# Transformer tower on eight cores: another order of loads and another form of the tokenizer's first product

**Profiler page.** The page is one execution under the profiler, slowest core; times in us unless marked ns, Lnnn a source line. Parts: engine busy times, 40 slices in busy tenths (PEclk is TensorE's granted clock), DMA queues, the critical chain, the costliest instruction groups (busy, mean ns, idle before and its releaser), DMA issues.

```text
span 150.8 us, 2130 instructions; the slowest of 8 cores (146.4 to 150.8 us)
## 1 busy us (share of the span) xinstructions
PE 133.8 (89%) x778; PEld 80.2 (53%) x778; DVE 72.4 (48%) x201; ACT 48.3 (32%) x126; POOL 32.8 (22%) x48
## 2 busy tenths in 40 slices
PE   5598897999899999896599897989999999999990
PEld 4254563536634665575378664434564565464350
DVE  0001653500574104498712667864467939945603
ACT  3001441352473341211220226245431832641320
POOL 8210200100100001246300490060014303501701
PEclk9999999999999999999956999999999999999998
DMA  4899999999999999999976000010001001000000
GB/s 114 157 289 337 323 348 328 341 342 341 337 289 294 347 335 356 341 299 349 339 168 147 26 0 0 14 49 0 0 0 52 11 2 49 10 0 4 0 0 20
DMA packets 7243, 25.47 MB, mean 169 GB/s; under 512 B 1317, under 2 KB 2425, under 8 KB 5881
## 3 DMA queue, kind: packets, MB, share of 16 engines
q1 hardware_dynamic: 6800, 25.11, 52.6%
q10 hardware_dynamic: 434, 0.24, 0.8%
HBM read 24.61 MB, written 0.07 MB: 164 GB/s over the span
## 4 chain that ended last, share of the span: by engine, by line
PE 59%; DVE 16%; issue 8%; DMA 6%; POOL 4%; SPq 3%; ACT 2%; POOLq 0%; DVEq 0%; ACTq 0%
PE f_bank L509 7%; PE a_bank L509 6%; PE a_bank L674 5%; PE f_bank L860 5%; DMA w<-in_weights 4%; PE f_bank L877 3%; PE a_bank L548 2%; SPq L426 2%; POOL rstd L438 2%; PE f_bank L526 2%; PE a_bank L630 2%; DMA w<-w 2%; PE a_bank L526 2%; PE s_bank L522 2%; PE s_bank L844 2%
## 5 line engine op out<-in xcount | busy, mean ns | idle before, releaser
L438 POOL TENSOR_TENSOR rstd<-var_eps,minus_half 72x1 f32<-72x1 f32 x14 | 8.1, 583 | 99.5 <-DVE var_eps L1220 93.9
L877 PE MATMUL f_bank<-w,hid 128*72 128x256 f32 x64 | 15.5, 382 | 0.0
L1218 DVE BATCH_NORM_STATS2 stats<-a_bank 72x6 f32<-72x256 f32 x4 | 1.7, 428 | 24.2 <-PE a_bank L674 8.4
L509 PE MATMUL a_bank<-w,xt 128*72 128x256 f32 (+1 forms) x40 | 12.8, 445 | 0.5 <-ACT xt L1026 0.5
L860 PE MATMUL f_bank<-w,x 128*72 128x512 f32 x24 | 11.0, 597 | 0.2 <-ACT x L1135 0.2
L509 PE MATMUL f_bank<-w,xt 128*72 128x512 f32 (+1 forms) x28 | 10.2, 505 | 0.9 <-DVE xt L1237 0.6
L877 PEld LDWEIGHTS f_bank<-w,hid 128*72 128x72 f32 x64 | 8.6, 143 | 3.8
L674 PE MATMUL a_bank<-w,scratch 128*72 128x256 f32 x36 | 8.3, 380 | 0.1
L509 PEld LDWEIGHTS a_bank<-w,xt 128*72 128x72 f32 x40 | 5.8, 153 | 4.4 <-issue 2.8
L548 PE MATMUL a_bank<-w,scratch 128*72 128x256 f32 x12 | 5.6, 640 | 2.6 <-DMA w<-in_weights 2.6
L993 ACT ACTIVATE z<-centred,rstd 72x128 f32<-72x128 f32 x5 | 2.0, 401 | 18.3 <-POOL rstd L438 18.3
(11 more groups left out here) (264 smaller groups left out, 260.3 us busy)
## 6 DMA issues: line engine op xcount, KB each, us to landing
w<-in_weights SPq DMA_DIRECT2D x10, 1024.0 KB, 25.2
w<-in_weights SPq DMA_DIRECT2D x6, 768.0 KB, 20.6
w<-in_weights SPq DMA_DIRECT2D x8, 512.0 KB, 16.8
w<-in_weights SPq DMA_DIRECT2D x12, 256.0 KB, 17.0
w<-in_residuals SPq DMA_DIRECT2D x1, 1440.0 KB
w<-w SPq DMA_DIRECT2D x18, 36.0 KB
kc<-in_constants SPq DMA_DIRECT2D x1, 279.0 KB, 7.6
scratch<-in_patches ACTq DMA_DIRECT2D x3, 72.0 KB, 6.1
```

The costliest lines, as they stand in the source:

```text
L438: nc.gpsimd.tensor_tensor(rstd[:, n:n + 1], var_eps[:, n:n + 1], minus_half[:], ALU.pow).then_inc(rstd_ready, 1)
L509: last = nc.tensor.matmul(o, lhs[:, k], weight(name, k, n, cols), start=start and k == 0, stop=stop and k == kn - 1)
L877: product = nc.tensor.matmul(o, hid[:, k], weight(f"e{e}_down", k, D, slice(0, D)), start=k == 0 and not last, stop=k == FB - 1)
```

**Timings so far.**

| | us |
|---|---|
| device time, median of 3 runs | 152.71 (152.43 to 153.18) |
| span of the profiled execution, slowest core (core 0) | 150.8 |
| spans of the eight cores | 146.4 to 150.8 |
| TensorE matmuls busy on core 0 | 133.8 (89%) |
| VectorE, ScalarE, GpSimd busy on core 0 | 72.4, 48.3, 32.8 |
| DMA on core 0 | 25.47 MB, mean 169 GB/s |

**Computes.**

```python
def tower(x):                                   # x: (16, 3, 96, 96)
    h = tokenizer(x)                            # 36 tokens of 256 features an image
    h = h + linear_attention_block(layernorm(h))
    h = h + mixture_of_experts(layernorm(h))    # 2 shared, 16 routed experts, top 4
    h = h + softmax_attention(layernorm(h))
    return h + gated_encoder_layers(layernorm(h))   # 4 encoder layers, top 2

def tokenizer(x):
    patches = patchify(x, 16)                   # (16, 36, 768)
    h = silu(patches @ W1 + b1)                 # W1: (768, 256)
    return h @ W2 + b2                          # W2: (256, 256)
```

**Change tried.** W1 comes in two transfers of 384 KB in place of three of 256 KB, and the patches in one of 216 KB in place of three of 72 KB. The constants are split: the identity (64 KB) follows W1, and the rest (block masks and image columns, about 215 KB) follows the weights W2 and qkv; GpSimd and VectorE wait for that rest with a semaphore of its own. The bias columns move to ScalarE's queue. In the W1 product the blocks of W1 (128x128) are now stationary and the 72 patches stream, so that the sum lies with features on partitions, in one bank for each half of the features; the copy and the transposes go, and Silu reads each half when it is full. Seven matmuls on zeros instead of four run ahead of the first half, and two more between the halves. (A float32 matmul stands as two instructions in the rows of TensorE.)

```diff
--- before.py
+++ after.py
@@ -24,7 +24,7 @@
 KP = PATCH // P
 FF = 1024
 FB = FF // P
-W1_PARTS = 3
+W1_PARTS = 2
 KW = KP // W1_PARTS
 BANK = 512
 SHARED, ROUTED, TOPK = 2, 16, 4
@@ -50,7 +50,7 @@
 UP_GROUPS = [(e, min(PER_BANK, MOE - e)) for e in range(0, MOE, PER_BANK)]
 
 
-WARM = {"load": 4, "norm0": 1, "norm1": 4, "norm2": 6, "heads": 8, "rest": 5, "pieces": 1, "rows": 2, "back": 2,
+WARM = {"load": 7, "half": 2, "norm0": 1, "norm1": 4, "norm2": 6, "heads": 8, "rest": 5, "pieces": 1, "rows": 2, "back": 2,
         "norm4": 8}
 
 
@@ -286,9 +286,8 @@
 
 
         w_dma = {name: sem(f"{name}_dma") for name in source}
-        patch_dma = [sem(f"patch_dma{k}") for k in range(W1_PARTS)]
-        ident_dma, bias_dma, row_dma, gates_dma = (
-            sem(n) for n in ("ident_dma", "bias_dma", "row_dma", "gates_dma"))
+        patch_dma, ident_dma, shape_dma, bias_dma, row_dma, gates_dma = (
+            sem(n) for n in ("patch_dma", "ident_dma", "shape_dma", "bias_dma", "row_dma", "gates_dma"))
         zeros_set, row_zero = sem("zeros_set"), sem("row_zero")
         first_row_zero, first_row_set = sem("first_row_zero"), sem("first_row_set")
 
@@ -300,7 +299,7 @@
         residual_ready = sem("residual_ready")
         half_set, dve_step = sem("half_set"), sem("dve_step")
 
-        tok_full, tok_copied, tok_t_full, tok_ready = (sem(n) for n in ("tok_full", "tok_copied", "tok_t_full", "tok_ready"))
+        tok_full, tok_ready = sem("tok_full"), sem("tok_ready")
 
         ones_set = sem("ones_set")
         qk_full, v_full = sem("qk_full"), sem("v_full")
@@ -403,9 +402,10 @@
             names = iter(source)
             for k in range(W1_PARTS):
                 load(next(names))
-            sp.dma_start(kc[:], constants).then_inc(ident_dma, 16)
-            load(next(names))
-            sp.dma_start(bias[:], biases).then_inc(bias_dma, 16)
+            sp.dma_start(kc[:, K_IDENT:K_BLOCK], constants[:, K_IDENT:K_BLOCK]).then_inc(ident_dma, 16)
+            for _ in range(2):
+                load(next(names))
+            sp.dma_start(kc[:, K_BLOCK:], constants[:, K_BLOCK:]).then_inc(shape_dma, 16)
             for dst, src in ((rt, router), (gt, gate), (be2_rows, be2)):
                 sp.dma_start(dst[:], src).then_inc(gates_dma, 16)
             for name in names:
@@ -447,7 +447,7 @@
 
             for pad in (qt, on):
                 nc.gpsimd.memset(pad[:], 0.0).then_inc(pads_zero, 1)
-            pool.wait_ge(ident_dma, 16)
+            pool.wait_ge(shape_dma, 16)
             for i in range(IMG):
                 for c in range(C):
                     nc.gpsimd.tensor_copy(vx[:, c, i, P:], kc[tokens, K_IMAGE + i:K_IMAGE + i + 1]
@@ -540,20 +540,22 @@
             total = a_bank[2][0:T, 0:D]
 
             pe.wait_ge(zeros_set, 1)
-            stay_warm(a_bank[1], "load")
-            for k in range(KP):
-                if k % KW == 0:
-                    pe.wait_ge(patch_dma[k // KW], 16)
-                    wait_weight(f"tok_w1{k // KW}")
-                last = nc.tensor.matmul(a_bank[0][0:T, 0:D], xp[:, k], w[:, D * k:D * (k + 1)],
-                                        start=k == 0, stop=k == KP - 1)
-            last.then_inc(tok_full, 1)
+            stay_warm(f_bank[0], "load")
+            tok_bank = [a_bank[1], a_bank[0]]
+            pe.wait_ge(patch_dma, 16)
+            for part in range(W1_PARTS):
+                wait_weight(f"tok_w1{part}")
+                for c in range(C):
+                    for k in range(KW * part, KW * (part + 1)):
+                        last = nc.tensor.matmul(tok_bank[c][:, 0:T], w[:, D * k + P * c:D * k + P * (c + 1)], xp[:, k],
+                                                start=k == 0, stop=k == KP - 1)
+                    if part == W1_PARTS - 1:
+                        last.then_inc(tok_full, 1)
+                if part < W1_PARTS - 1:
+                    stay_warm(f_bank[0], "half")
             pe.wait_ge(row_dma, 16)
             pe.wait_ge(first_row_set, 1)
             add_bias(total, "tok_b2")
-            pe.wait_ge(ident_dma, 16)
-            pe.wait_ge(tok_copied, 1)
-            transpose_tokens(a_bank[1], z).then_inc(tok_t_full, 1)
             wait_weight("tok_w2")
             for k in range(C):
                 pe.wait_ge(tok_ready, k + 1)
@@ -565,6 +567,7 @@
             for j in range(3):
                 add_bias(qkv_bank[j], "l0_qkv_b", slice(D * j, D * (j + 1)))
             stay_warm(f_bank[0], "norm0")
+            pe.wait_ge(ident_dma, 16)
             norm_transposed()
             wait_weight("l0_qkv")
             t.more(norm_t_ready, C)
@@ -976,10 +979,9 @@
             t = Tally(act_e)
             a = nc.scalar
 
-            for k in range(W1_PARTS):
-                f = slice(KW * k, KW * (k + 1))
-                act_e.dma_start(xp[:, f], patches[:, f]).then_inc(patch_dma[k], 16)
+            act_e.dma_start(xp[:], patches).then_inc(patch_dma, 16)
             nc.scalar.preload_act_table_set("silu_and_others")
+            act_e.dma_start(bias[:], biases).then_inc(bias_dma, 16)
 
             act_e.wait_ge(row_zero, 1)
             act_e.dma_start(row[0:1], rows.unsqueeze(0)).then_inc(row_dma, 16)
@@ -1007,9 +1009,9 @@
 
 
             act_e.wait_ge(bias_dma, 16)
-            act_e.wait_ge(tok_t_full, 1)
             for c in range(C):
-                a.activation(xt[:, c], features(a_bank[1], c), ACT.Silu, bias=bc("tok_b1", c)).then_inc(tok_ready, 1)
+                act_e.wait_ge(tok_full, c + 1)
+                a.activation(xt[:, c], [a_bank[1], a_bank[0]][c][:, 0:T], ACT.Silu, bias=bc("tok_b1", c)).then_inc(tok_ready, 1)
 
             norm_taken("g1", "be1")
             nc.scalar.preload_act_table_set("exp_and_others")
@@ -1254,11 +1256,6 @@
             total = a_bank[2][0:T, 0:D]
             v.memset(zeros[:], 0.0).then_inc(zeros_set, 1)
 
-            dve.wait_ge(tok_full, 1)
-            v.tensor_copy(z[:], a_bank[0][0:T, 0:D]).then_inc(tok_copied, 1)
-
-
-
             t.more(sum_full)
             step(v.bn_stats(stats[:], total))
             step(v.bn_aggr(mv[:, 0], stats[:]))
@@ -1277,6 +1274,7 @@
                 dve.wait_ge(elu_exp, 2 * n)
                 v.scalar_tensor_tensor(qk[:, f], qk_e[:, f], 1.0, qk_pos[:, f], ALU.min, ALU.add).then_inc(elu_ready, 1)
 
+            dve.wait_ge(shape_dma, 16)
             elu(1, 1)
             dve.wait_ge(v_full, 1)
             for i in range(IMG):
```

**After the run.** Change in run time: +1.2%.

The changed kernel takes 154.1 us in the median of 15 runs (153.48 to 154.9), the kernel before 152.71 (150.69 to 153.93): a ratio of 1.0117 with a 95% interval of 1.0089 to 1.0144. It is slower by about 1.4 us in the medians, 1.8 us by the ratio. The spans of the cores went from 146.4 to 150.8 us (mean 148.2) to 148.7 to 151.8 us (mean 150.4) in the two profiled executions. Over the timed runs the mean of the eight cores' spans is 150.2 us for the changed kernel (15 runs) and 148.6 us for the kernel before (ten runs of a later job, counting only those in the chip's fast state).

A forecast was written before the change was run, and what follows sets the result against it. Core 0's first 18 us were taken as bound by data, then TensorE. About 1.9 us from an earlier root, 0.3 us from faster matmuls and perhaps some tenths from larger rows made about 2.5 us: 150.2 us, 8 in 10 between 148.4 and 151.7.

The forecast's parts named there:

- The first half needs only 600 KB and is there near 5 us: Loads ahead of the W1 product: 600 KB for the first half instead of 984 KB in all, there near 5 us.
- Zeros from 1.06 us on should lift the clock before the second half: TensorE around the W1 product: matmuls on zeros from 1.06 us should raise its clock before the second half.
- The second sum comes at 11 us, on core 0 instead of 15 and on core 2 instead of 12.4: W2's sum on TensorE: estimated at 11 us on core 0 instead of 15, on core 2 instead of 12.4.
- The block constants, landing at 13.4 us, set GpSimd's root at 14.0 us: GpSimd's first root: constants land at 13.4 us, copies take 0.56 us, root near 14.0 instead of 15.93 us.
- Core 0 gains about 2.5 us, and the other cores gain less: Spans of the cores: core 0, the slowest, gains about 2.5 us; the others, already faster early on, gain less.
- The later stages just shift: Stages after the early part of the kernel: they should only move in time; no size of their own given.
- The "eight" and "four matmuls": TensorE on core 0: eight matmuls behind the last W1 wait take 3.66 us; four W2 matmuls take 1.95 us.
- its best case, 2.7 us: Whole kernel: the slowest core moves by 2.7 us at best, 1.5 us at worst.

**Why the prediction was wrong.**

The prediction was a gain of 2.5 us, 150.2 us; the change cost 1.4 us in the medians (152.71 to 154.1 us), outside the range given.

**The main cause.** The cores come to the qkv product 2.3 us later in the mean (15.9 to 18.2 us), and take as long from there to the end as before (132.4 and 132.3 us). Over the timed runs the mean of the cores' spans rose from 148.6 to 150.2 us. Two parts of the change do it. First, the product starts 2.0 us later (6.4 instead of 4.3 us in the mean), since its first matmul now waits for larger transfers. With these loads put alone into the kernel before, the qkv product started 0.9 us later and the mean span over the timed runs was 149.6 us (148.4 for the kernel before in the same job). Second, the matmuls with blocks of W1 stationary stream only 72 columns, and behind them TensorE is at 1.2 GHz: W2's four instructions took 1.91 us on all eight cores, where they had taken 1.05 us on seven before. Put alone into the kernel before, this form made the qkv product start 0.5 us later, although it drops a copy and two transposes, and the mean span was 149.3 us. Both together without the added zeros gave a start at 17.8 us, 2.0 us later, which is more than the sum of the two; the last 0.3 us is within the spread of the cores.

**The first half needs only 600 KB and is there near 5 us.** This step failed by size. The bytes were divided by the pace of the old loads, 984 KB by 7.58 us, but the patches in one transfer landed 4.2 to 6.3 us after their issue at 0.74 us, and the first matmul came at 5.0 to 7.1 us. Before, the first third of the data released it at 4.0 to 4.7 us, and the matmuls of that third ran while the rest was coming. The change doesn't wait for fewer bytes ahead of its first matmul but for more, 600 KB in place of 328 KB, and that was the comparison to make. Neither of the two larger transfers is the late one by itself: the first half of W1, issued together with the patches, landed 0.1 to 0.2 us ahead of them on every core.

**Zeros from 1.06 us on should lift the clock before the second half.** This was the step that carried the gain. The zeros ran for 3.4 us on every core, but TensorE then sat idle until the patches came; on five cores the clock was at the lower level for the whole product, and on the three where it had risen it fell again, on core 7 to a granted 0.50 from 12 to 15 us. These three falls came after waits of 1.9 to 2.4 us, two for the patches and one for the bias row, so that they don't tell the wait from the short streams. On core 3, though, TensorE was busy for 9.00 of 9.00 us from 7 to 16 us and still at the lower level. That it is the short streams and not the late data that keep the clock from rising was shown from both sides: with W1 streaming 256 columns again and the same late data, W2 took 1.05 us on seven cores; with early data and short streams it took 1.67 us or more on seven; with the blocks put alone into the kernel before it took 1.66 us or more on all eight, and with their streams made three times as long and nothing else changed, 1.03 to 1.05 us on all eight. The Trainium skill ("TensorE: Matmul & The Clock Gate", Part 1) says that the default state is throttled and that activity releases the throttle. The long streams here agree with it; the short ones show that an engine that the profile counts as fully busy need not rise.

**The second sum comes at 11 us, on core 0 instead of 15 and on core 2 instead of 12.4.** W2 ended at 14.1 us at the earliest, on core 7, at 14.3 us on core 0 and at 15.7 us on core 2. The form without copy and transposes was to save 1.2 us between product and W2. From the end of the product to the end of W2, core 2 took 2.6 us before and takes 2.6 us after: on its chain of waits the bias row (0.85 instead of 0.49 us) and W2 (1.72 instead of 1.07 us), both at the lower level, took the saving back.

**The block constants, landing at 13.4 us, set GpSimd's root at 14.0 us.** They landed at 12.5 to 14.0 us, near the forecast, and it didn't matter: on all eight cores the root then waited for VectorE, which waited for W2. On core 7 it came at 15.0 us and had waited 1.4 us, on core 0 at 15.3 us. A transfer that the prediction didn't look at was in the path instead. The bias row, 14 KB issued at the same 3.86 us, now has the qkv weights and the bias columns issued ahead of it and landed after 7.64 us; core 7 waited 2.37 us for it. Where TensorE waited for this row, the wait ended at 9.4 to 11.2 us in the kernels with the old loads (four cores) and at 10.8 to 12.2 us in those with the new ones (13 cores); which of the two new loads ahead of it does that was not separated.

**Core 0 gains about 2.5 us, and the other cores gain less.** Core 0, the one core whose clock rose late before, did gain: 2.1 us (span 150.8 to 148.7 us). But only 0.9 us of that lies ahead of the qkv product (18.2 to 17.3 us), and the other 1.2 us is luck, a higher granted clock between 70 and 83 us (0.87 instead of 0.74). Nor is core 0 the slowest as a rule: in 19 later runs of the kernel before it was so in four. The others had a clock to lose, and their starts moved back by 0.5 to 4.1 us. Reading the rise on core 2 as the rule that zeros would bring to all was the error: it came in a product with 256-column streams, the very thing that the change took away.

**The later stages just shift.** This held for before and after in the mean of the cores (132.4 and 132.3 us), but not core by core: what follows the qkv product took 131.2 to 134.8 us in the changed kernel, by how far and how often the clock fell between 70 and 100 us, and the slowest core was slow by that (134.8 us on core 7, which had started first). The price of single parts in the time isn't settled, therefore. Undoing the streams or the loads alone started the qkv product sooner than the changed kernel, by 0.6 and 1.9 us in the mean, and the time did not fall with it (155.35 and 154.18 us); the profiled executions spent 1.0 and 1.3 us more behind it, with a lower granted clock between 70 and 83 us. In the mean span over the timed runs, undoing the loads is worth about 1 us (149.4 us, where kernels with the late loads have 150.2 and 150.6), and undoing the streams nothing (150.6 us), although the short streams cost 0.7 us when put alone into the kernel before. Why the clock falls more often there in some kernels stays open.

Two smaller points. The "eight" and "four matmuls" of the prediction are instructions, two to a matmul; nothing hangs on that. And its best case, 2.7 us, gives 150.0 us, so that the lower end of its range, 148.4 us, has no working.

**What to carry to other kernels.**

When operands of a matmul are exchanged, look at the length of the stream that results, and not only at the engine time: here short streams with a full weight load each kept TensorE at half clock for the matmuls behind them too, and put alone they delayed the next product by 0.5 us, although a copy and two transposes were saved. A first part of the data that starts work early was worth more here than fewer, larger transfers (0.9 us at the next product), and a small transfer, the bias row, became the last to land on one core when the loads were reordered. Read the level of TensorE's clock from the durations of equal instructions on several cores, since the clock column reads 1.00 also before the first rise. And ask of the slowest core whether it is slow by the stage that was changed: here it was the one that left that stage first.

**What the runs showed of the hardware that was not expected.**

A TensorE that is busy without a pause can stay at 1.2 GHz: 9.00 of 9.00 us on core 3, in matmuls of 72 columns, zeros, and 256 columns behind them. Streaming the same 72 columns three times made the chain up to the next product shorter (15.5 instead of 16.4 us in the mean), although it is three times the work. What follows the qkv product took between 131.1 and 135.8 us on single cores of these executions, with the same work each time, and the granted clock goes with it: 131.8 us in the mean at 0.87 between 70 and 83 us, 133.2 at 0.61, and 135.5 at 0.61 with 0.90 from 83 to 100 us.
